# Issuing the thirteen transfers of the next unit one per group in a causal attention

### What is the reference?

```python
scores = jnp.einsum('bhid,bhjd->bhij', Qh, Kh) / jnp.sqrt(jnp.asarray(Dh, dtype=x.dtype))
causal = jnp.tril(jnp.ones((S, S), dtype=x.dtype))
scores = scores * causal - NEG_BIG * (1.0 - causal)
attn = jax.nn.softmax(scores, axis=-1)
vals = jnp.einsum('bhij,bhjd->bhid', attn, Vh)
```

### Which lines change?

The thirteen transfers of the next unit are no longer issued together ahead of group 0. Transfer number g is issued at group g, for g from 0 to 12, ahead of whatever else SyncE issues in that group, and each waits until the products of the group before it (of group 35 of the unit before, for g = 0) are done. The order of the thirteen stays: q, k, then v. The first unit's load, in the stage before, still sends all thirteen together.

```diff
+UNIT_PIECES = 2 * 3 * 2 + 1
...
-def load_unit(e, t, qs, ks, v, parts1, v1, arrived, v_arrived):
+def load_unit(e, t, qs, ks, v, parts1, v1, arrived, v_arrived, pieces):
...
+    rows = [(r, n, w) for r in range(2) for n in range(3) for w in range(2)]
+    for piece in pieces:
+        if piece < len(rows):
+            r, n, w = rows[piece]
+            first = w * half + n * DH1
+            e.dma_start((qs, ks)[r][first:first + DH1].bitcast(F32), at_step(parts_v, t)[(Q_PARTS, K_PARTS)[r][n], r, w])\
+                .then_inc(arrived, 16)
+        else:
+            e.dma_start(v[:], at_step(v1, t)).then_inc(v_arrived, 16)
...
-            def load(s):
+            def load(s, piece):
-                wait(e, pv_done, (s.t - 1) * NG)
-                if isinstance(s.t, int) and s.t == 1:
+                wait(e, pv_done, (s.t - 1) * NG + piece)
+                if isinstance(s.t, int) and s.t == 1 and piece == 0:
                     e.wait_ge(ones_ready, W)
-                load_unit(e, s.t, qs[s.slot], ks[s.slot], v[s.slot], parts1, v1, unit_in[s.slot], v_in[s.slot])
+                load_unit(e, s.t, qs[s.slot], ks[s.slot], v[s.slot], parts1, v1, unit_in[s.slot], v_in[s.slot], (piece,))
 
             def body(at):
-                if at(1) is not None and not (isinstance(at(1).t, int) and at(1).t == 0):
-                    load(at(1))
                 for g in range(NG):
+                    if g < UNIT_PIECES and at(1) is not None and not (isinstance(at(1).t, int) and at(1).t == 0):
+                        load(at(1), g)
                     if g == LOAD_LAST_AT and at(0) is not None:
                         load_last(e, at(0).t)
```

More of the change, by code:

```diff
@@ L1156, in body @@
                         e.wait_ge(ones_ready, 2)
-                        load_unit(e, 0, first_qs, first_ks, first_v, parts1, v1, unit_in[0], v_in[0])
+                        load_unit(e, 0, first_qs, first_ks, first_v, parts1, v1, unit_in[0], v_in[0], range(UNIT_PIECES))
             pipelined(e, NBLK, 4, body, ahead=2)
```

### What did one profiled run look like?

The page is one execution under the profiler, slowest core; times in us unless marked ns, Lnnn a source line. Parts: engine busy times, 40 slices in busy tenths (PEclk is TensorE's granted clock), DMA queues, the critical chain, the costliest instruction groups (busy, mean ns, idle before and its releaser), DMA issues. The chain is left out here.

```text
span 4032.9 us, 76777 instructions
## 1 busy us (share of the span) xinstructions
PE 3656.3 (91%) x24368; PEld 2022.6 (50%) x24368; DVE 2921.4 (72%) x3996; ACT 2273.8 (56%) x4059; POOL 1566.6 (39%) x1926
## 2 busy tenths in 40 slices
PE   6767799999999999989996989889898989989898
PEld 3456355555555555467773433444334444444436
DVE  6734888888878888357766877777777787878732
ACT  7822355555555555434440766666766676767762
POOL 1100488887878888754441111111111111211110
PEclk9978799999999999989995999998999898989978
DMA  3335001101101101046675033333333333322205
GB/s 127 119 130 200 32 9 38 40 9 38 40 7 41 38 9 60 11 151 209 209 191 127 19 48 54 54 54 53 54 48 54 53 54 44 50 41 45 47 12 168
DMA packets 249989, 280.88 MB, mean 70 GB/s; under 512 B 65146, under 2 KB 208634, under 8 KB 239354
## 3 DMA queue, kind: packets, MB, share of 16 engines
q1 hardware_dynamic: 247354, 275.41, 28.0%
q10 hardware_dynamic: 2240, 0.46, 0.1%
HBM read 149.33 MB, written 117.44 MB: 66 GB/s over the span
## 5 line engine op out<-in xcount | busy, mean ns | idle before, releaser
L1760 DVE TENSOR_REDUCE attend_part<-attend_item_ps 128x2 f32<-128x1024 f32 (+3 forms) x1280 | 1294.8, 1060 | 344.5 <-PE attend_item_ps L1627 234.8
L1710 ACT ACTIVATE attend_probs<-attend_score_ps 128x512 f32<-128x512 f32 (+1 forms) x2304 | 1178.0, 574 | 596.8 <-PE attend_score_ps L1661 581.3
L927 POOL TENSOR_TENSOR attend_sum_p<-attend_sum_p,attend_probs 128x512 f32<-128x512 f32 x640 | 881.2, 1406 | 176.4 <-ACT attend_probs L901 172.2
L901 ACT ACTIVATE attend_probs<-attend_score_ps,attend_scale_u 128x512 f32<-128x512 f32 x1024 | 625.8, 687 | 533.5 <-PE attend_score_ps L810 524.6
L1742 POOL TENSOR_SCALAR_AFFINE_SELECT attend_probs<-attend_probs 128x128 f32<-128x128 f32 x1024 | 277.4, 295 | 1506.2 <-ACT attend_probs L1710 1502.6
L960 DVE TENSOR_REDUCE attend_part<-attend_item_ps 128x1 f32<-128x512 f32 x1024 | 657.1, 685 | 103.4 <-PE attend_item_ps L820 99.7
L1661 PE MATMUL attend_score_ps<-first_qs,first_ks 49*128 49x512 f32 (+3 forms) x1280 | 336.2, 453 | 64.3 <-DMA first_qs<-attend_row 48.5
L1661 PE MATMUL attend_score_ps<-attend_qs,attend_ks 49*128 49x512 f32 (+3 forms) x1280 | 357.4, 472 | 36.1 <-DMA attend_qs<-attend_row 27.0
L1677 PE MATMUL attend_pv_ps<-attend_probs,attend_v 128*32 128x512 f32 (+3 forms) x2560 | 328.0, 594 | 13.0 <-POOL attend_probs L1742 8.4
L1661 PEld LDWEIGHTS attend_score_ps<-attend_qs,attend_ks 49*128 49x128 f32 x1280 | 178.2, 205 | 320.4 <-ACT attend_probs L1710 254.7
L1661 PEld LDWEIGHTS attend_score_ps<-first_qs,first_ks 49*128 49x128 f32 x1280 | 167.8, 195 | 323.4 <-ACT attend_probs L1710 240.8
(11 more groups left out here) (227 smaller groups left out, 5217.6 us busy)
## 6 DMA issues: line engine op xcount, KB each, us to landing
qk<-project_qk SPq DMA_DIRECT2D x32, 512.0 KB, 3.7
parts<-middle_hi SPq DMA_DIRECT2D x32, 512.0 KB, 3.7
parts<-middle_lo SPq DMA_DIRECT2D x32, 512.0 KB, 4.4
v<-between_vs SPq DMA_DIRECT2D x64, 256.0 KB, 3.1
attend_v<-v SPq DMA_DIRECT2D x12, 1024.0 KB, 24.9
first_qs<-parts SPq DMA_DIRECT2D x48, 256.0 KB, 9.1
first_ks<-parts SPq DMA_DIRECT2D x48, 256.0 KB, 20.1
attend_qs<-parts SPq DMA_DIRECT2D x48, 256.0 KB, 8.7
```

What stands on the lines that cost most here:

```text
L901: e.activation(probs[:, x % RING, w], score_ps[:, (x * W + w) % BANKS], ACT.Exp, scale=scale_u[:, s.side, w:w + 1]).then_inc(exp_done, 1)
L927: e.tensor_tensor(sum_p[:, s.slot, w], a, probs[:, x % RING, w], ALU.add).then_inc(added_p, 1)
L1710: e.activation(probs[:, x % RING, columns_of(g)], score_ps[:, x % BANKS, columns_of(g)], ACT.Exp, scale=DH1 ** -0.5).then_inc(exp_done, 1)
L1760: last = e.tensor_reduce(part[:, u_ * W:(u_ + 1) * W, j, kc], bank[:, :, pos:pos + width], AX.X, ALU.max)
```

### How long did it take before?

| what | value |
|---|---|
| profiled execution, time | 4,034.61 us |
| its span | 4,032.9 us |
| granted TensorE clock over the span | 0.922 |
| TensorE busy | 3,656.3 us (91%) |
| VectorE, ScalarE busy | 2,921.4 us (72%), 2,273.8 us (56%) |
| one unit, 2857.9 to 2961.6 us: TensorE busy | 91.81 of 103.70 us, clock 0.93 |
| the same unit, 2888.5 to 2897.1 us | TensorE busy 8.60 of 8.60 us, clock 0.53 |
| the same unit, 2897.1 to 2920.7 us | TensorE busy 22.72 of 23.60 us, clock 1.00 |
| a transfer of q from issue to landing: least, median, most | 4.2, 8.7, 13.3 us |
| SyncE in that unit: first of thirteen loads, v, first of the four row transfers | issued at 2856.23, 2862.62, 2863.13 us |
| products of group 10 end, first use of the next unit's q and k | about 2895.6, 2901.76 us |
| TensorE waiting for "issue" before scores | 15.1 us, 6 times |

### Did it help?

Faster: a run takes 3.1% less time than it did.

The changed kernel takes 3,896.28 us (median of four runs, 3,892.05 to 3,901.63), against 4,021.15 us for the kernel before, measured beside it (4,012.01 to 4,030.75, four runs). The ratio is 0.969, with a 95% interval of 0.9663 to 0.9716. The forecast was 3,918 us, between 3,892 and 3,955.

What follows compares the result with a forecast made beforehand. TensorE was taken to set the pace in the second attention, except for one stall a unit. From 4,022.8 us, 75.5 of waiting and 33 of slow clock came off, giving 3,914, taken as 3,918 us, range 3,892 to 3,955.

Steps and rivals of the forecast that it cites:

- the wait for the row: Second attention, group 10: TensorE waits for block 2's row of minus maxima in 14 of 16 units, 75.5 us in all.
- the slow clock behind the wait: Groups after the group 10 stall: granted clock 0.53 for some 8.6 us, costing 2.4 us a unit, 33 us over 14.
- the 0.9 us estimated for the group that was resumed: Second attention: the group resumed after the stall loses about 0.9 us, beside 1.46 us in the next group.
- the row would be early: Block 2's row, issued at group 0 behind one 256 KB piece, should land some 15 us before group 10.
- the last piece of k would land in time: Issued after group 10's products, first used in group 14, 6.2 us later; fastest such transfer 4.2 us, so no new stall.
- The way to a slower kernel: Late piece: 15 units wait 7.5 us at group 14, lose 2.4 us to clock; 4,063 us; chance of slower 0.02.
- SyncE's extra waits: Thirteen more waits on SyncE, claimed to be off the path.
- The sum, 3,914 us: Whole kernel: 4,022.8 us less 75.5 us of stalls and 33 us of slow clock.
- pieces that come late: A piece late here and there would cost a little, so 3,918 us was taken instead of 3,914 us.

### Why was the prediction right, and where it was short?

The main cause is shown. In the kernel before, the small transfers that carry the row of maxima for query block 2 were issued right behind the 4 MB load of the next unit in the same queue. TensorE stood still until they landed, 75.5 us in all, and behind the wait the granted clock was at the lower level of 1.2 GHz, for some 7 to 13 us. With the load in one burst as before but moved behind the four row transfers, the kernel took 3,904.8 us, and in five more runs beside the changed kernel 3,903.5 against 3,899.2 us. So practically the whole gain of 125 us comes from the row no longer standing behind the load.

Point by point:

- The forecast took the wait for the row to be the only large stall in a unit, worth 75.5 us in 14 stalls. The sum held, and after the change there is no wait for the row. But one of the 14 was of 0.2 us and cost no clock; 13 were stalls, of 2.9 to 7.5 us.
- That the slow clock behind the wait would come back too held in kind, and was undersized: the forecast put 2.4 us on each of 14 stalls, 33 us. The stretch from the products of group 8 to those of group 19 fell by 126.4 us over the 16 units, 50.9 us beyond the waits, 3.9 us for each of the 13 stalls. This is the term that was mis-sized. It was read from one unit, one of the cheapest of those with a long wait: there the clock was back at 1.00 after 8.6 us and the stretch lost 3.0 us beyond its 7.53 us wait, and the 0.9 us estimated for the group that was resumed was too small even for that unit. Another unit, with a wait of 7.22 us, had 0.50 for 9.2 us and 0.77 for 8 us more, and lost 5.1 us. The clock behind the wait of 7.22 us, in the kernel before (it stands third from the right):

```profile
2668.80:2678.00 9.20, 9.19 (x47) 4.44 (x47) 5.33 (x5) 5.32 (x10) 0.00 (x0) 0.50 0.01 3
2678.00:2686.00 8.00, 8.00 (x82) 3.38 (x78) 5.30 (x9) 4.77 (x9) 0.00 (x0) 0.77 0.01 3
```

- The slow clock is the result of the wait and not of the traffic. With the row issued late, at a DMA share of 0.01 during the wait, 16 waits of 3.4 us raised the time by 114 us over the changed kernel, twice the 55.1 us of waiting. A shorter wait does not make the slow clock behind it cheap: the 16 waits of 3.4 us cost 3.0 us each on top. In the kernel before, the nine waits of 6.2 to 7.5 us cost 4.2 us each on average and the four of 2.9 to 3.8 us 3.6 us. That is why shortening the wait helps less than removing it: with v alone moved behind the row, 40.4 us of waiting stayed, about half, and the kernel took 3,978.8 us, two thirds of the way back up to the 4,023.3 us of the kernel before in those runs. In the traces the granted clock is recorded at 0.50 or at 1.00 and nowhere else. The Trainium skill, "TensorE: Matmul & The Clock Gate", Part 1, says that the array runs at 1.2 GHz after it has idled and at 2.4 GHz when busy, and that no setting between these two was measured. By that rule, the 0.50 behind each wait is the lower level and the 0.77 a mix of both, and the traces agree.
- That the row would be early and that the last piece of k would land in time held. In one unit the row was issued by 2802.8 us, and block 2's first scores came at about 2825 us without a wait. A piece took 4.1 to 4.2 us from issue to landing in the median; the last one was issued 5.5 us ahead of its use. The margin was 1.2 to 1.7 us in the 15 units, so the plan of one piece a group works, but not by much. The way to a slower kernel, a late last piece, didn't happen.
- That SyncE's extra waits cost nothing held: TensorE never waited for a piece.
- The sum, 3,914 us, was rounded up to 3,918 us for pieces that come late, of which there were none. It lies 18 us above the 3,896 measured, and 18 us is what the clock's term was short of (50.9 against 33). So the forecast time was near because that term was the smaller one, not because it was well read.

That the row stands behind the load in one queue was only part of the story of how the load delays it. With the load first and the row issued by ScalarE into a queue of its own, in groups 3 to 6, the waits fell to 33.6 us and not to nothing, and the kernel took 3,974.9 us: in one unit the last 2 KB transfer of the row was issued 13.5 us before TensorE could go on, beside the load and at a DMA share of 1.00. The Trainium skill, "DMA: Bandwidth & Descriptors", section "Issuing engines are not separate DMA queues", says that transfers from any engine run on the same sixteen DMA engines and interleave. The trace agrees, with these 13.5 us. Its section "Queues, rings and completion order" adds that a DMA engine takes turns between its queues, packet by packet. From that one would expect a small transfer in another queue to pass most of the load; measured, TensorE went on as the last of the twelve transfers of q and k landed, 2.7 us ahead of v, so the row passed v and little else.

### What carries over to other kernels?

A small transfer that an engine will wait for goes out ahead of the bulk load, not behind it; whether the load then goes in one burst or in pieces made no measurable difference here. Another queue was no substitute for the order here: with the row in a queue of its own beside the load, 33.6 of the 75.5 us of waiting stayed. When a stall of TensorE is priced, add the slow clock behind it and read it from several stalls, by the whole stretch until the pace is back: here it was 2.6 to 5.3 us in the units with a wait of 6 to 7.5 us, and 3.0 us on average behind waits of half that length.

### What did the hardware show that was not expected?

- A wait of 3.4 us, with a DMA share of 0.01, was enough for the clock to fall and to stay at 0.50 for 8.1 us of unbroken work; such waits cost 3.0 us on average on top of themselves. One wait of 1.49 us, with the load under way in another queue, cost at least 4.2 us, while waits of 0.65 to 0.76 us left the clock at 1.00.
- The time at the lower level differs from stall to stall under the same work: 8.6 us at 0.53 behind one wait of 7.53 us, and 9.2 us at 0.50 with 8.0 us at 0.77 after it behind one of 7.22 us.
- With 4 MB under way in another queue, TensorE had to wait until 13.5 us after the issue of a 2 KB transfer that had at most three like it ahead in its own queue.
- A burst with a DMA share of 0.89 left TensorE at clock 1.00 and busy for 23.28 of 25.00 us.
